# A tile's pair products as one matmul per sample in four column tiles, with the table and the first layer in the same tile

## The chip, the cores and the metric
One NeuronCore of a Trainium2 chip runs the whole program. The metric is device time in microseconds (us) of one execution; less is better. Engines are named as the profile names them: PE is TensorE (PEld its weight loads), DVE VectorE, ACT ScalarE, POOL GpSimd, SP SyncE.

## The reference
The forward pass of a recommendation model (DLRM) for 2048 samples, all in float32. Each sample has one dense vector of 128 and 26 embeddings of 128, each read from its table by an index.

```python
e = jnp.stack([tbl_0[ids[:, 0]], ..., tbl_25[ids[:, 25]]], axis=1)
combined = jnp.concatenate((dense_features[:, None, :], e), axis=1)     # (2048, 27, 128)
interactions = jnp.einsum('bfd,bgd->bfg', combined, combined)           # (2048, 27, 27)
z = jnp.concatenate((dense_features, interactions[:, iu, ju]), axis=1)  # iu, ju: upper triangle, 351 pairs
h = jnp.concatenate([z, dense_features], axis=1)                        # 607 columns
h = jnp.maximum(h @ W_top1 + b_top1, 0.0)                               # 512
h = jnp.maximum(h @ W_top2 + b_top2, 0.0)                               # 256
y = h @ W_top3                                                          # (2048, 1)
```

## The kernel before, in words
The 2048 samples are 16 tiles of 128 (`TILES`, `LAST` is 15). For each tile the 27 vectors of each sample have to stand in `feats` with their 128 features on the partitions, then every sample's 27 by 27 products are made, the 351 different ones are laid out as rows of samples (`pairs`), turned, and sent through the three layers.

Rows get into `feats` in two ways. For the nine small tables (1,000 or 1,250 rows) PE looks rows up: DVE makes a one-hot of 8 or 10 chunks of 256 samples (two tiles at once), and PE multiplies the table, held in two parts (`table_hi`, `table_lo`), by it, which is 16 or 20 matmuls (`look_up`, L623). For the others POOL issues gathers, one per table and tile (17 a tile, 18 in the first two; L352), into a ring of six slots of `rows`, and PE turns them by transposes (`turn_rows`, L634), in five chunks a tile. Both land in a ring of three PSUM banks called `side`; ACT empties the banks in the ring's order (L372, L379) and counts `side_read`. `SIDE_OF` is the list of that order, written out by `side_order`.

All engines run the same plan, unrolled: for each tile t below 15 four segments s = 0 to 3. In segment s PE turns chunk s of the rows of tile t + 1 (chunks 3 and 4 in segment 3) and does the look-ups of the next two tiles that `LOOK_AT` names: one in each segment, two in the first segment of an odd tile. Every engine works its own list in order, so a wait holds up all that is behind it on that engine; they meet at semaphores.

```python
LOOK_AT = ((0,), (1,), (2,), (3,), (4, NS), (5,), (6,), (7,))
TURNS_AT = ((0,), (1,), (2,), tuple(range(3, NC)))
```

The products (`products`, L657) of a tile come in two parts, in segments 0 and 2 (four smaller parts for tile 15). A call takes two samples of `feats`, 27 columns each, 59 from the first to the last with the gap of 5 between them, as stationary operand against the 54 columns of the same two samples, in one half of the array's columns (`tile_position`); it makes four blocks of 27 by 27, two of which mix the samples and are not read. A part has 32 such calls, and there are four PSUM banks for them, two a part. ACT copies the wanted blocks to `diag` (`read_products`, L399), four copies of 32 partitions a part. In segment 0 of the next tile DVE brings them into `table` by a transpose of 32 by 32 blocks (L515), copies a few columns (L519) and writes `pairs` (L525). PE turns these in segment 1 of that next tile (`turn_pairs`, L668), ACT copies them out (L409), and the first layer follows in segment 2 (L676 for the pairs, L678 for the dense columns), the second in segment 3 (L687), the third in segment 0 of the tile after (L695). DVE does the bias and relu of both layers (L529). One bank, `mlp`, serves the turn of the pairs and all three layers.

After tile 14 the tail does what is left of tiles 13, 14 and 15, with tile 15's first layer in the banks of the products (L749, L756), and the last results are stored.

Of the kernel before, what the change touches and what calls it, by code (L numbers as in the profile page):

```python
# [52 lines left out]
BANK_GROUPS = 8  # L53
# [9 lines left out]

HALVES = 2
HALF = P // HALVES
HALF_COLS = GS // HALVES * SLOTS

# [25 lines left out]
def parts_of(t):  # L93

    return (PART_BANKS,) * 2 if t < LAST else (1,) * 4


def part_no(t, r):
    return 2 * t + r
# [14 lines left out]


def side_order():
# [6 lines left out]
    for t in range(LAST):  # L123
        for s in range(SEGS):
            sides += [("turn", NC * (t + 1) + k) for k in TURNS_AT[s]]
            sides += [("look", v) for v in lookups_at(t, s)]
    return {side: n for n, side in enumerate(sides)}
# [11 lines left out]
def tower_program(nc, gather_ids, small_ids, dense_cols, dense_rows, small_tables, large_tables,  # L139
                  w_pairs, w_dense, w_dense2, w2, w3, b1, b2, y):  # L140
    ctx = ExitStack()
    with ctx:
# [73 lines left out]
        pairs_t_ready = sem("pairs_t_ready")  # L216
# [57 lines left out]
        def turn_bank(q):  # L274
            return side[SIDE_OF["turn", q] % SIDES]

# [80 lines left out]
        def _(act):  # L357
# [33 lines left out]
            def read_products(t, r):  # L391
                n, banks = part_no(t, r), parts_of(t)[r]
                act.wait_ge(prod_full, n + 1)
                if r == 0 and t >= 2:
                    act.wait_ge(table_made, t - 1)
                at = r * banks * BANK_GROUPS * SLOTS
                for i in range(GS):
                    part = slice(i * W, (i + 1) * W)
                    last = nc.scalar.activation(  # L399
                        diag[t % 2][part, at:at + banks * BANK_GROUPS * SLOTS]  # L400
                        .rearrange("p (k g x) -> p k g x", k=banks, g=BANK_GROUPS),
                        prod[n % 2][part, 0:banks * BANK].rearrange("p (k x) -> p k x", k=banks)
                        [:, :, 0:BANK_GROUPS * HALF_COLS]
                        .rearrange("p k (g h x) -> p k g h x", g=BANK_GROUPS, h=HALVES)[:, :, :, i % HALVES, :], ACT.Copy)
                last.then_inc(prod_read, 1)

            def copy_pairs(t, bank=mlp):
                act.wait_ge(pairs_turned, t + 1)
                nc.scalar.activation(pairs_t[:, :], bank[0:PR, 0:PC * P], ACT.Copy).then_inc(pairs_t_ready, 1)  # L409
# [41 lines left out]
            for t in range(LAST):  # L451
                for s in range(SEGS):
                    if s % 2 == 0:
                        read_products(t, s // 2)
                    if s == 0 and t >= 2:
                        copy_result(t - 2)
                    if t + 1 < TILES:
                        for k in TURNS_AT[s]:
                            empty_turn(t + 1, k)
                        if s == 1:  # L460
                            place_dense(t + 1)
                    for v in lookups_at(t, s):
                        empty_lookup(v)
                    if s == 1 and t >= 1:
                        copy_pairs(t - 1)
            read_products(LAST, 0)
            copy_result(LAST - 2)
            read_products(LAST, 1)
            copy_pairs(LAST - 1)
            read_products(LAST, 2)  # L470
            read_products(LAST, 3)
            act.wait_ge(l1_full, LAST)
            for n in range(N1):
                last = nc.scalar.activation(h1[:, n * P:(n + 1) * P], mlp[:, n * P:(n + 1) * P], ACT.Relu,
                                            bias=b1_sb[:, n:n + 1])
            last.then_inc(h1_ready, 1)
            copy_pairs(LAST, side[2])
# [6 lines left out]
            nc.scalar.activation(h2[:, 0:P], side[0][:, 0:P], ACT.Relu, bias=b2_sb[:, 0:1])\  # L484
# [4 lines left out]
        def _(dve):  # L489
# [20 lines left out]
            def make_table(t):  # L510
                dve.wait_ge(prod_read, part_no(t, len(parts_of(t)) - 1) + 1)
# [64 lines left out]
            for t in range(TILES):  # L576
                for s in range(SEGS):
# [3 lines left out]
                    if s == 0 and t >= 1:  # L581
                        make_table(t - 1)
# [18 lines left out]
        def _(pe):  # L601
# [61 lines left out]
            def turn_pairs(t, bank=mlp):  # L663
                pe.wait_ge(pairs_made, t + 1)
                if t and bank is mlp:
                    pe.wait_ge(y_ready, t)
# [151 lines left out]
```

## Time and profile before
| | |
|---|---|
| time, median of 3 runs | 381.51 us (380.93 to 382.64) |
| the profiled execution's time | 382.12 us |
| its span, first to last instruction | 380.3 us |
| mean granted clock of TensorE, as a share of full speed | 0.991 |
| PE busy | 361.1 us, 95% |
| DVE, POOL, ACT busy | 267.4, 264.2 and 212.6 us |

The span is what the trace covers; the time also has what lies before the first and after the last instruction, 1.8 us here. Each row of a view names a line (L657 is line 657 of the kernel), an engine, an operation, what is written and read, the shapes, and a count. A matmul in float32 shows as two loads and two matmuls. Matmuls overlap, so their pace is read from starts, not from durations.

### The profile page before, as it was taken

Reading aid. Unit: us, or ns where it says so; the run is one execution under the profiler, and the core shown is the slowest. Engines: PE = TensorE matmul, PEld = TensorE weight load, DVE = VectorE, ACT = ScalarE, POOL = GpSimd, SP = SyncE. Lnnn points to the kernel's source line nnn. Section 1 sums busy time; section 2 is a strip of 40 time slices with the busy share of each in tenths; the row PEclk is TensorE's granted clock in tenths of the full one; section 3 lists DMA queues with packets and bytes.
Section 4 is the critical chain, followed back from the end, with each engine's and each line's share of the span. In section 5 each row is a group of like instructions: output and inputs, shape, how many; then the busy total and the mean of one; then the engine's idle time right before and its main releaser. Section 6 shows DMA issues by size and latency. Waiting matters only on the chain.

```text
span 380.3 us, 10762 instructions
## 1 busy us (share of the span) xinstructions
PE 361.1 (95%) x4426; PEld 346.6 (91%) x4426; DVE 267.4 (70%) x757; ACT 212.6 (56%) x361; POOL 264.2 (69%) x282
## 2 busy tenths in 40 slices
PE   8998969899999999999999999999999999998997
PEld 7797859899989999899998999899998999998887
DVE  6799956868586847959486867868488685853241
ACT  3477755637375555537565573556547273755562
POOL 6778777777777777777777777777777777775000
PEclk9999978999999999999999999999999999999999
DMA  8996263332333332423233242333333332211000
GB/s 176 249 237 208 70 186 88 81 88 81 73 97 80 82 90 73 91 76 92 77 94 94 71 98 68 88 85 85 85 88 82 91 82 75 66 56 50 2 2 0
DMA packets 25318, 34.77 MB, mean 91 GB/s; under 512 B 8506, under 2 KB 19154, under 8 KB 25270
## 3 DMA queue, kind: packets, MB, share of 16 engines
q0 software_dynamic: 8768, 17.97, 18.7%
q1 hardware_dynamic: 14422, 15.96, 16.7%
q8 instruction: 35, 0.57, 0.6%
q10 hardware_dynamic: 2080, 0.15, 0.5%
q14 instruction: 13, 0.11, 0.1%
HBM read 34.05 MB, written 0.01 MB: 90 GB/s over the span
## 4 chain that ended last, share of the span: by engine, by line
PE 66%; DVE 11%; POOL 9%; ACT 6%; issue 5%; DMA 2%; DVEq 0%
PE side L623 22%; PE prod L657 14%; PE mlp L676 10%; POOL rows L352 9%; PE mlp L687 7%; PE side L634 5%; DVE table L515 5%; DVE onehot L501 4%; ACT diag L399 4%; PE mlp L678 3%; PE mlp L668 2%; ACT feats L379 2%; DMA rows<-in_tbl,ids 1%; DVE pairs L525 1%; PE mlp L695 1%
## 5 line engine op out<-in xcount | busy, mean ns | idle before, releaser
L352 POOL DMA_INDIRECT rows<-in_tbl,ids x274 | 263.4, 961 | 84.4 <-issue 80.6
L501 DVE TENSOR_SCALAR onehot<-wanted,row_no 125x256 fp32r<-125x256 int32 (+1 forms) x564 | 176.7, 385 | 20.1 <-PE side L623 12.6
L623 PE MATMUL side<-onehot,table_hi 125*128 125x256 f32 x566 | 144.6, 294 | 2.4 <-ACT feats L379 1.7
L623 PE MATMUL side<-onehot,table_lo 125*128 125x256 f32 x566 | 139.4, 284 | 0.0
L623 PEld LDWEIGHTS side<-onehot,table_hi 125*128 125x128 f32 x566 | 108.7, 192 | 5.0 <-issue 4.6
L623 PEld LDWEIGHTS side<-onehot,table_lo 125*128 125x128 f32 x566 | 108.9, 192 | 0.0
L399 ACT ACTIVATE diag<-prod 32x432 f32<-32x432 f32 (+1 forms) x136 | 68.1, 501 | 63.7 <-PE prod L657 59.2
L379 ACT ACTIVATE feats<-side 128x512 f32<-128x512 f32 (+2 forms) x80 | 78.8, 1031 | 41.2 <-PE side L634 40.8
L529 DVE TENSOR_SCALAR h<-mlp,b_sb 128x128 f32<-128x128 f32 x86 | 24.9, 346 | 78.6 <-PE mlp L678 59.5
L372 ACT ACTIVATE feats<-side 128x256 f32<-128x256 f32 x71 | 47.9, 674 | 41.4 <-PE side L623 31.6
L657 PE MATMUL prod<-feats 128*59 128x54 f32 (+1 forms) x2048 | 63.2, 219 | 1.0 <-ACT feats L379 1.0
L657 PEld LDWEIGHTS prod<-feats 128*59 128x59 f32 (+1 forms) x2048 | 58.9, 135 | 5.3 <-ACT feats L379 1.2
L676 PE MATMUL mlp<-pairs_t,w_sb 117*128 117x128 f32 x360 | 50.1, 275 | 0.0
L634 PE MATMUL side<-ident,rows 128*128 128x128 f32 x274 | 42.1, 279 | 3.3 <-DMA rows<-in_tbl,ids 3.3
L676 PEld LDWEIGHTS mlp<-pairs_t,w_sb 117*128 117x128 f32 x360 | 45.1, 191 | 0.1
L634 PEld LDWEIGHTS side<-ident,rows 128*128 128x128 f32 x274 | 31.6, 143 | 4.7 <-DMA rows<-in_tbl,ids 3.5
L515 DVE STREAM_TRANSPOSE table<-diag 128x864 f32<-128x864 f32 x16 | 32.1, 2006 | 4.5 <-ACT diag L399 4.5
L687 PE MATMUL mlp<-h,w_sb 128*128 128x128 f32 x240 | 29.3, 275 | 0.7 <-DVE h L529 0.7
L687 PEld LDWEIGHTS mlp<-h,w_sb 128*128 128x128 f32 x240 | 28.1, 192 | 0.9 <-DVE h L529 0.9
L678 PE MATMUL mlp<-dense,w_sb 128*128 128x128 f32 x120 | 23.2, 274 | 0.0
L678 PEld LDWEIGHTS mlp<-dense,w_sb 128*128 128x128 f32 x120 | 18.2, 191 | 0.0
L618 PE MATMUL side<-onehot,feats 125*128 125x256 f32 x64 | 16.2, 411 | 1.0 <-DVE onehot L501 0.9
(57 smaller groups left out, 149.9 us busy)
## 6 DMA issues: line engine op xcount, KB each, us to landing
wanted<-in_small_ids SPq DMA_DIRECT2D x63, 128.0 KB
rows<-in_tbl,ids POOLq DMA_INDIRECT x274
feats<-in_tbl SPq DMA_DIRECT2D x7, 448.0 KB
dense<-in_dense_rows SPq DMA_DIRECT2D x16, 64.0 KB, 3.9
w_sb<-in_w_pairs SPq DMA_DIRECT2D x1, 702.0 KB
table<-in_tbl SPq DMA_DIRECT2D x1, 560.0 KB
w_sb<-in_tbl SPq DMA_DIRECT2D x1, 560.0 KB
w_sb<-in_w SPq DMA_DIRECT2D x1, 512.0 KB
```

Source lines behind the costliest of these rows:

```text
L352: gp.indirect_dma_start(rows[:, q % SLOTS_OF_ROWS, f * D:(f + 1) * D], None, large_tables[g + f], bass.IndirectOffsetOnAxis(ap=ids[:, t, g ...
L372: nc.scalar.activation(slot_of_pair(v), look_bank(v)[:, 0:BS].rearrange("d (j b x) -> d j b x", j=JT, x=2), ACT.Copy)\
L379: nc.scalar.activation(slots_of(t, 1 + NS + g, m), turn_bank(q)[:, 0:m * P].rearrange("d (f b x) -> d f b x", f=m, x=2), ACT.Copy)\
L399: last = nc.scalar.activation(diag[t % 2][part, at:at + banks * BANK_GROUPS * SLOTS] .rearrange("p (k g x) -> p k g x", k=banks, g=BANK_GR ...
L501: made = nc.vector.tensor_scalar(onehot[v % 2][:, c - row_nos_at(h), :], wants, row_no[:, c:c + 1], None, ALU.is_equal)
L515: nc.vector.transpose(by_row[:, :, 0:SLOTS].rearrange("p i j -> p j i"), diag[t % 2][:, :].rearrange("p (n j) -> p j n", j=SLOTS)).then_in ...
L623: last = nc.tensor.matmul(look_bank(v)[:, 0:BS], part_of(part, k)[:, c * D:(c + 1) * D], onehot[v % 2][:, c, :], start=(c == 0 and part is ...
L634: last = nc.tensor.transpose(turn_bank(q)[:, f * P:(f + 1) * P], rows[:, q % SLOTS_OF_ROWS, f * D:(f + 1) * D], ident[:, :])
L657: last = nc.tensor.matmul(prod[m % 2][h * HALF:h * HALF + own, to:to + HALF_COLS], half[:, 0:own], half.rearrange("d (s w) -> d s w", w=W) ...
L676: nc.tensor.matmul(mlp[:, n * P:(n + 1) * P], w1_sb[0:PR, c * H1 + n * P:c * H1 + (n + 1) * P], pairs_t[:, c * P:(c + 1) * P], start=(c == ...
L678: last = nc.tensor.matmul(mlp[:, n * P:(n + 1) * P], w1_sb[:, PC * H1 + n * P:PC * H1 + (n + 1) * P], dense[t % DENSE][:, :], start=False, ...
L687: last = nc.tensor.matmul(mlp[:, n * P:(n + 1) * P], w2_sb[:, c * H2 + n * P:c * H2 + (n + 1) * P], h1[:, c * P:(c + 1) * P], start=(c == ...
```

## The change
Products: a call now takes one sample, 27 columns against the same 27 (32 stationary columns in tiles 0 and 1), in one of four column tiles of 32. A tile has 128 calls in one part at the start of segment 0, into two banks; tile 15 has two parts of one bank. The blocks that mixed samples are gone. ACT copies a bank as one block of 128 partitions by 432 columns, two copies a tile.

Order: DVE makes the table in segment 0 of the same tile, behind the relu of the first layer of the tile before; PE turns the pairs at the end of segment 2 (`PAIRS_AT`), into a bank of the ring `side` in place of `mlp`, and does the first layer at the end of segment 3. The second layer of a tile is in segment 1 of the next, the third in segment 2 ahead of the pairs. In the tail only the second and third layer of tile 14 and the products and layers of tile 15 are left. The adding of the two dense weight parts and the waits for the weights come a tile earlier.

```diff
-BANK_GROUPS = 8
+BANK_GROUPS = 16
...
-HALVES = 2
-HALF = P // HALVES
-HALF_COLS = GS // HALVES * SLOTS
...
-    return (PART_BANKS,) * 2 if t < LAST else (1,) * 4
-
-
-def part_no(t, r):
-    return 2 * t + r
+    return (PART_BANKS,) if t < LAST else (1,) * PART_BANKS
...
+PAIRS_AT = 2
...
             sides += [("turn", NC * (t + 1) + k) for k in TURNS_AT[s]]
             sides += [("look", v) for v in lookups_at(t, s)]
+            if s == PAIRS_AT:
+                sides.append(("pairs", t))
+    sides.append(("pairs", LAST))
     return {side: n for n, side in enumerate(sides)}
...
+        def pairs_bank(t):
+            return side[SIDE_OF["pairs", t] % SIDES]
+
+        def tail_l2_bank(n):
+            return side[(SIDE_OF["pairs", LAST] + 1 + n) % SIDES]
...
-            def read_products(t, r):
-                n, banks = part_no(t, r), parts_of(t)[r]
-                act.wait_ge(prod_full, n + 1)
+            def read_products(t, r=0):
+                act.wait_ge(prod_full, t + r + 1)
                 if r == 0 and t >= 2:
                     act.wait_ge(table_made, t - 1)
-                at = r * banks * BANK_GROUPS * SLOTS
-                for i in range(GS):
-                    part = slice(i * W, (i + 1) * W)
-                    last = nc.scalar.activation(
-                        diag[t % 2][part, at:at + banks * BANK_GROUPS * SLOTS]
-                        .rearrange("p (k g x) -> p k g x", k=banks, g=BANK_GROUPS),
-                        prod[n % 2][part, 0:banks * BANK].rearrange("p (k x) -> p k x", k=banks)
-                        [:, :, 0:BANK_GROUPS * HALF_COLS]
-                        .rearrange("p k (g h x) -> p k g h x", g=BANK_GROUPS, h=HALVES)[:, :, :, i % HALVES, :], ACT.Copy)
+                columns = BANK_GROUPS * SLOTS
+                for k in range(parts_of(t)[r]):
+                    last = nc.scalar.activation(diag[t % 2][:, (r + k) * columns:(r + k + 1) * columns],
+                                                prod[(t + r) % 2][:, k * BANK:k * BANK + columns], ACT.Copy)
                 last.then_inc(prod_read, 1)
...
-            def copy_pairs(t, bank=mlp):
+            def copy_pairs(t):
                 act.wait_ge(pairs_turned, t + 1)
-                nc.scalar.activation(pairs_t[:, :], bank[0:PR, 0:PC * P], ACT.Copy).then_inc(pairs_t_ready, 1)
+                nc.scalar.activation(pairs_t[:, :], pairs_bank(t)[0:PR, 0:PC * P], ACT.Copy).then_inc(side_read, 1)
...
             for t in range(LAST):
                 for s in range(SEGS):
-                    if s % 2 == 0:
-                        read_products(t, s // 2)
-                    if s == 0 and t >= 2:
-                        copy_result(t - 2)
-                    if t + 1 < TILES:
-                        for k in TURNS_AT[s]:
-                            empty_turn(t + 1, k)
-                        if s == 1:
-                            place_dense(t + 1)
+                    if s == 0:
+                        read_products(t)
+                    for k in TURNS_AT[s]:
+                        empty_turn(t + 1, k)
+                    if s == 1:
+                        place_dense(t + 1)
                     for v in lookups_at(t, s):
                         empty_lookup(v)
-                    if s == 1 and t >= 1:
-                        copy_pairs(t - 1)
+                    if s == PAIRS_AT:
+                        copy_pairs(t)
+                        if t >= 1:
+                            copy_result(t - 1)
             read_products(LAST, 0)
-            copy_result(LAST - 2)
             read_products(LAST, 1)
-            copy_pairs(LAST - 1)
-            read_products(LAST, 2)
-            read_products(LAST, 3)
-            act.wait_ge(l1_full, LAST)
-            for n in range(N1):
-                last = nc.scalar.activation(h1[:, n * P:(n + 1) * P], mlp[:, n * P:(n + 1) * P], ACT.Relu,
-                                            bias=b1_sb[:, n:n + 1])
-            last.then_inc(h1_ready, 1)
-            copy_pairs(LAST, side[2])
+            copy_pairs(LAST)
...
             def make_table(t):
-                dve.wait_ge(prod_read, part_no(t, len(parts_of(t)) - 1) + 1)
+                dve.wait_ge(prod_read, t + len(parts_of(t)))
...
-                    if s == 0 and t >= 1:
-                        make_table(t - 1)
+                    if s == 0:
                         if t == 1:
+                            dve.wait_ge(w_in, 5 * 16)
+                        if t >= 1:
+                            finish_first_layer(t - 1)
+                        make_table(t)
+                        if t == 0:
                             dve.wait_ge(w_dense_in, 32)
                             nc.vector.tensor_tensor(w1_sb[:, PC * H1:], w1_sb[:, PC * H1:], h1[:, :], ALU.add)\
                                 .then_inc(w1_ready, 1)
-                            dve.wait_ge(w_in, 5 * 16)
-                    if s == 2 and 1 <= t < LAST:
-                        finish_first_layer(t - 1)
-                    if s == 3 and 1 <= t < LAST:
+                    if s == 1 and t >= 1:
                         finish_second_layer(t - 1)
-            make_table(LAST)
-            finish_second_layer(LAST - 1)
...
+            def products(t, r=0):
+                m = t + r
+                if t == 2:
...
-                own = HALF if t == 0 else TWO
-                banks = parts_of(t)[r]
-                for k in range(banks):
+                own = W if t < 2 else SLOTS
+                for k in range(parts_of(t)[r]):
                     for g in range(BANK_GROUPS):
-                        for h in range(HALVES):
-                            at = t % FEAT_TILES * FT + (((r * banks + k) * BANK_GROUPS + g) * HALVES + h) * TWO
-                            half = feats[:, at:at + HALF]
-                            to = k * BANK + g * HALF_COLS
-                            last = nc.tensor.matmul(prod[m % 2][h * HALF:h * HALF + own, to:to + HALF_COLS],
-                                                    half[:, 0:own],
-                                                    half.rearrange("d (s w) -> d s w", w=W)[:, :, 0:SLOTS],
-                                                    start=True, stop=True, tile_position=(0, h * HALF))
+                        for i in range(GS):
+                            n = ((r + k) * BANK_GROUPS + g) * GS + i
+                            at = t % FEAT_TILES * FT + n // 2 * TWO + n % 2 * W
+                            to = k * BANK + g * SLOTS
+                            last = nc.tensor.matmul(prod[m % 2][i * W:i * W + own, to:to + SLOTS],
+                                                    feats[:, at:at + own], feats[:, at:at + SLOTS],
+                                                    start=True, stop=True, tile_position=(0, i * W))
                 last.then_inc(prod_full, 1)
...
-            def turn_pairs(t, bank=mlp):
+            def turn_pairs(t):
                 pe.wait_ge(pairs_made, t + 1)
...
+                pe.wait_ge(side_read, SIDE_OF["pairs", t] - SIDES + 1)
+                for c in range(PC):
+                    last = nc.tensor.transpose(pairs_bank(t)[0:PR, c * P:(c + 1) * P], pairs[:, c * PR:(c + 1) * PR],
+                                               ident[:, :])
+                last.then_inc(pairs_turned, 1)
+
+            def first_layer(t):
+                pe.wait_ge(side_read, SIDE_OF["pairs", t] + 1)
+                if t:
                     pe.wait_ge(y_ready, t)
-                for c in range(PC):
-                    last = nc.tensor.transpose(bank[0:PR, c * P:(c + 1) * P], pairs[:, c * PR:(c + 1) * PR], ident[:, :])
-                last.then_inc(pairs_turned, 1)
-
-            def first_layer(t):
-                pe.wait_ge(pairs_t_ready, t + 1)
...
             for t in range(LAST):
                 for s in range(SEGS):
-                    if s % 2 == 0:
-                        products(t, s // 2)
-                    if s == 0 and t >= 2:
-                        third_layer(t - 2)
-                    if t + 1 < TILES:
-                        for k in TURNS_AT[s]:
-                            turn_rows(t + 1, k)
+                    if s == 0:
+                        products(t)
+                    for k in TURNS_AT[s]:
+                        turn_rows(t + 1, k)
                     for v in lookups_at(t, s):
                         look_up(v)
-                    if t == 1 and s == 1:
-                        pe.wait_ge(w1_ready, 1)
-                        pe.wait_ge(w_in, 5 * 16)
                     if s == 1 and t >= 1:
-                        turn_pairs(t - 1)
-                    if s == 2 and t >= 1:
-                        first_layer(t - 1)
-                    if s == 3 and t >= 1:
                         second_layer(t - 1)
+                    if s == PAIRS_AT:
+                        if t >= 1:
+                            third_layer(t - 1)
+                        turn_pairs(t)
+                    if s == 3:
+                        if t == 0:
+                            pe.wait_ge(w1_ready, 1)
+                            pe.wait_ge(w_in, 5 * 16)
+                        first_layer(t)
 
             products(LAST, 0)
-            third_layer(LAST - 2)
             products(LAST, 1)
-            turn_pairs(LAST - 1)
-            products(LAST, 2)
-            products(LAST, 3)
-            first_layer(LAST - 1)
+            second_layer(LAST - 1)
...
-            pe.wait_ge(prod_read, part_no(LAST, 3) + 1)
+            pe.wait_ge(prod_read, TILES + 1)
...
-            turn_pairs(LAST, side[2])
-            second_layer(LAST - 1)
-            pe.wait_ge(pairs_t_ready, TILES)
+            turn_pairs(LAST)
+            pe.wait_ge(side_read, SIDE_OF["pairs", LAST] + 1)
...
-                    last = nc.tensor.matmul(side[n][:, 0:P], w2_sb[:, c * H2 + n * P:c * H2 + (n + 1) * P],
+                    last = nc.tensor.matmul(tail_l2_bank(n)[:, 0:P], w2_sb[:, c * H2 + n * P:c * H2 + (n + 1) * P],
```

## Rows read from the trace of the kernel before
**Rows 1.** The page's first part: busy us, share of the span, instructions.
```profile
PE 361.1 (95%) x4426; PEld 346.6 (91%) x4426; DVE 267.4 (70%) x757; ACT 212.6 (56%) x361; POOL 264.2 (69%) x282
```
**Rows 2.** Windows, tiles 2 to 13: busy (instructions) of PE, PEld, DVE, ACT, POOL; clock, DMA, GB/s.
```profile
82.54:345.13 262.59, 257.55 (x3313) 250.46 (x3312) 191.87 (x556) 147.41 (x246) 198.52 (x211) 1.00 0.33 82
```
**Rows 3.** Waits of POOL: us in total, times, longest.
```profile
POOL rows L352 <- PE side L634: 2.7, 9, 0.3
```
**Rows 4.** Timeline, the last gather: start us, us.
```profile
348.52 0.94 POOL L352 DMA_INDIRECT rows<-in_tbl,ids  x1 [0.30 <-PE side L634]
```
**Rows 5.** DMA view of 350.0 to 350.6, the gathers' queue: packets, MB, share.
```profile
q0 software_dynamic: 30, 0.07, 38.3%
```
**Rows 6.** Timeline of PE in the tail: start us, us.
```profile
356.10 0.71 PE L634 MATMUL side<-ident,rows 128*128 128x128 f32 x5
...
365.33 0.94 PE L676 MATMUL mlp<-pairs_t,w_sb 117*128 117x128 f32 x6
...
369.01 1.06 PE L749 MATMUL prod<-dense,w_sb 128*128 128x128 f32 x8
...
372.45 2.84 PE L756 MATMUL prod<-pairs_t,w_sb 117*128 117x128 f32 x24
```
**Rows 7.** Groups by line and shape: busy us, mean ns of one, idle before.
```profile
L399 ACT ACTIVATE diag<-prod 32x432 f32<-32x432 f32 x120 | 62.7, 522 | 60.6 <-PE prod L657 56.3 <-issue 3.2
L657 PE MATMUL prod<-feats 128*59 128x54 f32 x1920 | 59.0, 218 | 0.0
L657 PEld LDWEIGHTS prod<-feats 128*59 128x59 f32 x1920 | 55.0, 135 | 3.9 <-issue 0.2
...
L687 PEld LDWEIGHTS mlp<-h,w_sb 128*128 128x128 f32 x240 | 28.1, 192 | 0.9 <-DVE h L529 0.9
...
L657 PEld LDWEIGHTS prod<-feats 128*64 128x64 f32 x128 | 3.9, 138 | 1.3 <-ACT feats L379 1.2
```
**Rows 8.** Timeline of PE, one part of products in tile 5.
```profile
157.39 1.94 PE L657 MATMUL prod<-feats 128*59 128x54 f32 x64
```
**Rows 9.** Windows, products alone: busy (matmuls), busy (loads), clock; tiles 5, 0, 1, 5.
```profile
157.40:159.10 1.70, 1.70 (x62) 1.70 (x64) 1.00 0.27 77
37.47:39.30 1.83, 1.83 (x62) 1.83 (x64) 1.00 0.27 83
58.30:59.20 0.90, 0.90 (x18) 0.90 (x20) 0.50 0.36 107
...
157.38:157.40 0.02, 0.01 (x2) 0.01 (x2) 1.00 0.00 0
```
**Rows 10.** The page's DMA parts: a queue's packets, MB, share; an issue's KB, us to landing.
```profile
q8 instruction: 35, 0.57, 0.6%
...
ids<-in_gather_ids ACTq DMA_DIRECT2D x1, 9.0 KB, 1.8
```
**Rows 11.** Waits of 157.4 to 201.1 us, two tiles.
```profile
PEld mlp L668 <- DVE pairs L525: 0.8, 1, 0.8
...
PEld side L623 <- issue: 0.4, 1, 0.4
```
**Rows 12.** Timeline of DVE in tiles 5 and 7: start us, us.
```profile
165.44 1.13 DVE L529 TENSOR_SCALAR h<-mlp,b_sb 128x128 f32<-128x128 f32 x4 [3.16 <-PE mlp L678]
...
195.27 2.49 DVE L501 TENSOR_SCALAR onehot<-wanted,row_no 125x256 fp32r<-125x256 int32 x8 [1.25 <-PE side L623]
197.68 2.03 DVE L515 STREAM_TRANSPOSE table<-diag 128x864 f32<-128x864 f32 x1
...
200.47 1.13 DVE L501 TENSOR_SCALAR onehot<-wanted,row_no 125x256 fp32r<-125x256 int32 x4
```
**Rows 13.** The chain in order of time, one look-up of 16 matmuls: start us, us.
```profile
159.92 1.91 PE side L623 x16
```
**Rows 14.** The turn of the pairs (L668): what PE's idle time before it waited for.
```profile
  DVE w_sb L585: 2.7, 2
```
**Rows 15.** Windows, 50 to 60 us, columns as in rows 2.
```profile
50.00:60.00 10.00, 6.67 (x67) 6.38 (x68) 6.57 (x22) 3.21 (x5) 7.56 (x9) 0.66 0.44 123
```

More of the change, by code:

```diff
@@ L215, in tower_program @@
         pairs_turned = sem("pairs_turned")
-        pairs_t_ready = sem("pairs_t_ready")
         l1_full = sem("l1_full")
@@ L483, in _ @@
             act.wait_ge(tail_l2_full, 1)
-            nc.scalar.activation(h2[:, 0:P], side[0][:, 0:P], ACT.Relu, bias=b2_sb[:, 0:1])\
+            nc.scalar.activation(h2[:, 0:P], tail_l2_bank(0)[:, 0:P], ACT.Relu, bias=b2_sb[:, 0:1])\
                 .then_inc(tail_h2_ready[0], 1)
@@ L597, in _ @@
             dve.wait_ge(tail_l2_full, 2)
-            finish(h2, side[1][:, 0:P], b2_sb, 1).then_inc(tail_h2_ready[1], 1)
+            finish(h2, tail_l2_bank(1)[:, 0:P], b2_sb, 1).then_inc(tail_h2_ready[1], 1)
         @block.tensor
@@ L636, in turn_rows @@
                 last.then_inc(turn_full, 1)
-            def products(t, r):
-                m = part_no(t, r)
-                if t == 2 and r == 0:
+            def products(t, r=0):
+                m = t + r
+                if t == 2:
                     pe.wait_ge(pads_ready, 2 * FEAT_TILES)
@@ L661, in products @@
                 last.then_inc(prod_full, 1)
-            def turn_pairs(t, bank=mlp):
+            def turn_pairs(t):
                 pe.wait_ge(pairs_made, t + 1)
-                if t and bank is mlp:
-                    pe.wait_ge(y_ready, t)
+                pe.wait_ge(side_read, SIDE_OF["pairs", t] - SIDES + 1)
                 for c in range(PC):
-                    last = nc.tensor.transpose(bank[0:PR, c * P:(c + 1) * P], pairs[:, c * PR:(c + 1) * PR], ident[:, :])
+                    last = nc.tensor.transpose(pairs_bank(t)[0:PR, c * P:(c + 1) * P], pairs[:, c * PR:(c + 1) * PR],
+                                               ident[:, :])
@@ L669, in turn_pairs @@
                 last.then_inc(pairs_turned, 1)
             def first_layer(t):
-                pe.wait_ge(pairs_t_ready, t + 1)
+                pe.wait_ge(side_read, SIDE_OF["pairs", t] + 1)
+                if t:
+                    pe.wait_ge(y_ready, t)
                 pe.wait_ge(dense_in[t % DENSE], 16 * (t // DENSE + 1))
```

## The prediction
> **What bounds the kernel now.** Read in this order. First the busy table: PE has 95% of the span and no other engine more than 70% [rows 1]. An average hides stages, so next the steady stretch, from the first products of tile 2 to those of tile 14, which is six pairs of tiles: 262.59 us, 43.77 us a pair, of which PE is idle 5.04 us in all, 0.84 a pair [rows 2]. There PE sets the pace. The same row shows the second limit: POOL issues 211 gathers in that stretch, one per 1.245 us, so the 34 gathers of a pair of tiles take 42.3 us, only 1.4 us less than PE needs. POOL hardly ever waits for PE (nine waits, 2.7 us [rows 3]); its last gather starts at 348.52 [rows 4] and 30 packets of its queue move between 350.0 and 350.6 [rows 5]. PE turns those rows at 356.10 [rows 6]. So PE is about 5.5 us behind POOL at the end; PE made faster gains at most that and the 2.7 us before it must wait for rows. The tail after 356.10 is 24.2 us of PE, ACT and DVE in turn.
>
> **The edit that decides: the product matmuls.** A part is 64 matmuls (32 calls, each two loads and two matmuls) in 1.94 us, the last lasting 0.218, so one starts every 27.4 ns [rows 7, 8]; with the change of array shape before and after, a part costs PE about 1.97 us, a pair of tiles four parts, 7.9 us. After it a tile has 128 calls, 256 matmuls, in one burst, at a pace s to be found; P = 256 s.
>
> What sets 27.4? Loads of 59, 64 and 128 columns take 135, 138 and 192 ns [rows 7]: 0.83 ns a column, two cycles at 2.4 GHz, so 59 columns take 49 ns of loading. Two matmuls, one in each column half, take 54.8 ns together: the two halves load at the same time, and a round costs one load plus 5 ns. The 64-wide ones of tile 0 fit: 62 in 1.83 us, 29.5 ns; and at half clock 18 in 0.90 us, 50 ns [rows 9]. Nearly doubled by the clock, and longer with the width, so the array sets the pace, not the issue of instructions. The first burst shows the issue: two loads and two matmuls started within 20 ns [rows 9].
>
> With 27 columns a load is 22.5 ns and a round 28 ns. The trace shows two column tiles at once, never four. If four run, s is 7 ns and P 1.8 us (2.1 if the 5 ns belong to each two); if two at a time, 14 ns and 3.6; if a matmul cannot start faster than now whatever its width, 27.4 and 7.0. These are the bounds. I take 7 ns, because the nearest row has both tiles loading at full rate side by side and the issue with room to spare.
>
> The Trainium skill (TensorEngine Tiling (Array Packing), Instruction Overhead) speaks against this: a matmul costs about 60 cycles however few columns it has, so no tiling should be taken from a dimension already small. That is 25 ns at 2.4 GHz, and by it, as an estimate, P would be 6.4 us. The two starts within 20 ns [rows 9] speak against it across tiles; it is the third rival below.
>
> **Instruction fetch.** Queue q8 brings 0.57 MB in 35 packets [rows 10]: 16 KB each, and 64 bytes for each of PE's 8,852 loads and matmuls, so a block is 256 instructions. The change adds 2,048 loads and as many matmuls, 0.26 MB. At 7 ns a matmul, a burst eats a block in 0.9 us, against 3.5 at the present pace. A small transfer takes 1.8 us to land and a packet 1.0 us of an engine (0.6% of 16 engines' span over 35) [rows 10], so a fetch is some 1.8 to 2.8 us. If PE has only two blocks in hand, a burst waits once, 0.9 to 1.9 us, and P is 2.7 to 3.7 us even with four tiles; with more in hand it waits for nothing. No burst shown is long enough to tell. The Trainium skill (Runtime: NRT & Kernel Launch, Instruction fetch mechanics) gives PE room for eight blocks of 16 KB, by which P stays 1.8; the block size agrees with 0.57 MB in 35 packets.
>
> **Waits removed and added.** Before, PE waits once a pair for the pairs table (0.8) and once for ACT, which is late after four product copies (0.4) [rows 11]: 1.2 us, both gone. The turn of the pairs now comes more than 8 us after the products; ACT reads them in two copies of 432 columns (0.52 each by the same copy on 32 partitions [rows 7]), not eight, and DVE needs 2.8 (197.68 to 200.47 [rows 12]).
>
> DVE's order makes a new wait, in each odd tile. When the first look-up of its first segment ends (195.27), DVE makes a one-hot (2.4), then the relu of the first layer (1.0, as at 165.44), the table (2.8), and only then the next one-hot (2.5) [rows 12]: 8.7 us. PE in that time has a look-up of 20 matmuls (2.4) and of 16 (1.9 and a switch of 0.1 [rows 13]), the second layer (16 at 0.115, 1.8) and two turns of 0.4 [rows 6]: 7.0. So PE waits some 1.7 to 1.9 us; I take 1.8. Even tiles have slack: one look-up fewer stands ahead of the table.
>
> The pairs also take a place in the ring of three side banks; ACT empties them in 0.5 us while PE still turns rows and looks up for 2.4, so this costs nothing; with that cover gone it would be the 0.5. SP's and POOL's queues keep their order; y's store and the dense load only get their signals at other points of the tile.
>
> So a pair of tiles costs PE 43.77 - 7.9 - 1.2 + 1.8 + 2 (P + 0.24) = 37.0 + 2P: 40.6 at P = 1.8, 44.2 at 3.6. At 40.6 PE is faster than POOL's 42.3 and waits for rows.
>
> **Start.** The table of tile 0 and its first layer move forward, into a stretch where PE waits for rows anyway (to 53.4). The wait of 2.7 us for table and weights goes [rows 14]; by tile 14 PE has done one first layer (3.6) and one third (0.5) more than now. About +1.0 us on tile 14's start, less what the products give.
>
> **Tail.** Tile 14 has no look-ups: from its start PE needs P + 4.5 to the last turn (now 345.13 to 356.10, 11.0). From the last turn: turn 0.5, first layer 3.6 (365.33 to 369.01), products P + 0.2, last half read 0.6, table 2.8, pairs turned and copied 1.0 = P + 8.7; second layer and dense products (2.7) hide behind reading and table. Before, the same way is 356.10 to 372.45, 16.35 [rows 6]. From 372.45 to the end, 7.85, is the same work.
>
> **The sum.** If P = 1.8: the rows come 2.7 us earlier than now, so the last turn is at 350.6 - 2.7 + 0.3 = 348.2; plus 10.5 plus 7.85 = 366.6. PE then idles in tile 14, and in the stretch from 50 to 60 us, where it stood idle for 3.3, the granted clock was 0.66 on average [rows 15], that is 6.8 us at half clock, 3.4 lost if PE had been busy; I take a bit under half of that, 1.5: 368.1. The execution's time is 382.12 at a span of 380.3, so 1.8 more: 370. The median of the runs is 381.51, 0.6 below the profiled one. P up to 2.9 gives the same within 2 us, since POOL binds.
>
> **The rivals.**
> 1. Two tiles at a time, or four with the fetch wait: P about 3.6. A pair is 44.2, 0.4 over now; tile 14 starts at 345.1 + 1.0 + 2.6 = 348.7, last turn 356.8, plus 12.3 plus 7.85 = 376.9, time 379. For it: only two tiles have been seen at once, and nothing shows blocks in hand. Against: PE's loads do overlap fully. Around it each us of P is worth 15 us.
> 2. Slower, through the fetch wait with two tiles at a time: P 4.4, 45.8 a pair, time 391. It decides from 15 ns a matmul on (P 3.8), where the time is that of now.
> 3. Slower, through a fixed pace: 27.4 ns a matmul, P 7.0, 51.0 a pair, time 430. For it: nothing in the trace starts a steady row of matmuls faster. Against: the pace doubles with the clock.
>
> **How the numbers follow.** Forecast 0.44, rival 1 0.36, rivals 2 and 3 0.10 each. Within 0.5% (1.9 us, about what a measurement of this kernel can tell from none) lies a part of rival 1. Faster: 0.44 + 0.22 of rival 1 = 0.66; same 0.10; slower: 0.04 of rival 1 and the two others, 0.24. Predicted 370. The range goes from 366 (no loss by the clock, and 2.5 us for the tail's terms) up to 388, which takes in rival 1 with 9 us for waits not seen; about 0.17 is left out above. The forecast's own range is 366 to 375.
>
> **What would show it.** L657's line as 4,096 matmuls, a tile's burst of 256 in about 2 us; a burst of 3.6 speaks for rival 1, evenly at 14 ns for two tiles, with one gap for the fetch. A pair of tiles at 42.3 to 42.6 and PE waiting on "DMA rows"; a wait of about 1.8 us for a one-hot in odd tiles unless rows are later still; the last gather near 346 without waits for PE; 18 us from last turn to end. The forecast is wrong if a burst takes over 3 us, or if PE waits for DVE in even tiles too.

## The result, and the profile after
The changed kernel takes 422.84 us, median of 10 runs (419.58 to 426.45), against 380.79 us before (380.06 to 382.64, 10 runs): a ratio of 1.107, 95% interval 1.104 to 1.111. It is slower by 42 us; the forecast was 370, with 366 to 388 as its range. The profiled execution took 419.02 us, with a span of 417.2.

The page of the kernel after, its busy table, the queue that brings code, the shares of the chain that ended last, and the groups of the products (columns as in [rows 7]):
```profile
PE 357.9 (86%) x6474; PEld 340.0 (82%) x6474; DVE 268.0 (64%) x761; ACT 161.6 (39%) x253; POOL 264.9 (63%) x282
...
q8 instruction: 51, 0.84, 0.8%
...
PE 68%; DVE 20%; issue 10%; ACT 0%; POOL 0%; DVEq 0%; POOLq 0%
...
L641 PE MATMUL prod<-feats 128*27 128x27 f32 (+1 forms) x4096 | 48.4, 193 | 32.2 <-issue 28.7
L641 PEld LDWEIGHTS prod<-feats 128*27 128x27 f32 (+1 forms) x4096 | 41.4, 104 | 38.0 <-issue 34.0
```
PE fell from 95% to 86% of a longer span. Ahead of the products PE stands idle for 32.2 us, beside 48.4 of work on them, and what ended most of that idle time, 28.7 us, is "issue": nothing that another engine signals. On the chain "issue" has 10%.

Next the same stretch as [rows 2], first products of tile 2 to first products of tile 14: windows of PE (busy, clock, DMA share, GB/s), then PE's waits inside it and POOL's over the run (us in total, times, longest).
```profile
90.73:384.34 293.61, 257.13 (x4850) 0.97 0.29 73
```
```profile
PE prod L641 <- issue: 20.4, 11, 2.7
PE side L608 <- DVE onehot L487: 11.1, 6, 2.1
```
```profile
POOL rows L354 <- PE side L619: 33.1, 13, 6.1
```
A pair of tiles takes 293.61 / 6 = 48.9 us, where it took 43.77 [rows 2]. Of the 36.9 us by which the span grew, this stretch has 31.0, the start ahead of it 8.2 (90.73 for 82.54), and the end is 2.3 shorter (32.9 for 35.2 us). PE is busy as long as before (257.1 us for 257.6 [rows 2]), though its products take 10 us less, because the rest runs in part at a lower clock; and it waits more, for code and for one-hots. POOL, the limit of the forecast, waits for PE 33.1 us where it waited 2.7 [rows 3].

One burst of products, in tile 4: the timeline of PE (start us, us), windows of its parts, and the code queue in the DMA view of 144.4 to 145.6 (packets, MB, share).
```profile
142.30 1.89 PE L641 MATMUL prod<-feats 128*27 128x27 f32 x202
146.73 0.66 PE L641 MATMUL prod<-feats 128*27 128x27 f32 x54 [2.54 <-issue]
```
```profile
142.30:142.55 0.25, 0.25 (x34) 1.00 0.03 12
142.55:144.00 1.45, 1.45 (x195) 1.00 0.42 110
```
```profile
q8 instruction: 1, 0.02, 5.1%
```
The first 202 matmuls start within 1.70 us, 8.4 ns each, and the first 34 a little faster (0.25 us, 7.4 each). Then PE does nothing for 2.5 us, in which one packet of code moves, and the last 54 follow at once. The last one starts at 147.20, 4.9 us after the first.

Not every burst keeps this pace. Windows of the first run of matmuls in tiles 7 and 8 (columns as in [rows 2]):
```profile
209.95:213.64 3.69, 3.30 (x256) 2.79 (x256) 0.00 (x0) 0.00 (x0) 2.77 (x4) 1.00 0.51 113
237.81:239.67 1.86, 1.86 (x223) 1.86 (x223) 1.13 (x4) 0.00 (x0) 0.03 (x1) 1.00 0.37 94
```
Tile 8 starts one every 8.3 ns, tile 7 one every 14.4 on average, at full clock and with no wait for code. Ahead of their gap the bursts of tiles 4, 6, 8, 10, 12 and 14 run at 8.3 to 9.1 ns, those of tiles 2, 3, 5, 7, 9 and 13 at 13 to 15. In the slow ones three or four of POOL's gathers run meanwhile, in the fast ones at most one; no run separates this from what else differs between the tiles, so the cause of the slow pace stays open.

The tail, timeline of PE:
```profile
394.50 0.71 PE L619 MATMUL side<-ident,rows 128*128 128x128 f32 x5
...
399.18 2.25 PE L641 MATMUL prod<-feats 128*27 128x27 f32 x242
403.52 0.30 PE L641 MATMUL prod<-feats 128*27 128x27 f32 x14 [2.10 <-issue]
```
From the last turn (394.50) to the end of the span it is 22.7 us, 1.5 less than before.

### The profile page after: what moved, and what is told of

Read it like the earlier page. It is cut to its first block, busy times and chain, and to the rows that moved or that the text cites. A ratio compares the mean times of both kernels' runs of the same rounds, so it can differ in the third digit from the quotient of the medians.

```text
span 417.2 us, 14756 instructions
## 1 busy us (share of the span) xinstructions
PE 357.9 (86%) x6474; PEld 340.0 (82%) x6474; DVE 268.0 (64%) x761; ACT 161.6 (39%) x253; POOL 264.9 (63%) x282
## 4 chain that ended last, share of the span: by engine, by line
PE 68%; DVE 20%; issue 10%; ACT 0%; POOL 0%; DVEq 0%; POOLq 0%
PE side L608 27%; DVE onehot L487 12%; PE prod L641 11%; PE mlp L661 10%; PE side L619 6%; DVE table L501 4%; PE mlp L672 3%; PE mlp L663 3%; PE side L603 3%; PE mlp L680 2%; DVE h L515 2%; PE side L650 1%; DVE table_lo L493 1%; PE side L687 1%; PE prod L735 1%
## 5 line engine op out<-in xcount | busy, mean ns | idle before, releaser
L608 PE MATMUL side<-onehot,table_hi 125*128 125x256 f32 x566 | 153.1, 305 | 16.1 <-DVE onehot L487 14.0
L608 PE MATMUL side<-onehot,table_lo 125*128 125x256 f32 x566 | 147.6, 296 | 1.2 <-issue 1.2
L608 PEld LDWEIGHTS side<-onehot,table_hi 125*128 125x128 f32 x566 | 115.6, 204 | 21.8 <-DVE onehot L487 13.7
L608 PEld LDWEIGHTS side<-onehot,table_lo 125*128 125x128 f32 x566 | 115.8, 205 | 1.4 <-issue 1.4
L374 ACT ACTIVATE feats<-side 128x256 f32<-128x256 f32 x71 | 46.6, 657 | 88.0 <-PE side L608 81.2
L641 PE MATMUL prod<-feats 128*27 128x27 f32 (+1 forms) x4096 | 48.4, 193 | 32.2 <-issue 28.7
L641 PEld LDWEIGHTS prod<-feats 128*27 128x27 f32 (+1 forms) x4096 | 41.4, 104 | 38.0 <-issue 34.0
L399 ACT ACTIVATE diag<-prod 128x432 f32<-128x432 f32 x32 | 15.4, 529 | 121.2 <-PE prod L641 121.2
L672 PE MATMUL mlp<-h,w_sb 128*128 128x128 f32 x240 | 30.4, 281 | 0.0
L603 PE MATMUL side<-onehot,feats 125*128 125x256 f32 x64 | 14.8, 384 | 1.0 <-DVE onehot L487 0.9
```

The costliest lines, as they stand in the source:

```text
L374: nc.scalar.activation(slot_of_pair(v), look_bank(v)[:, 0:BS].rearrange("d (j b x) -> d j b x", j=JT, x=2), ACT.Copy)\
L608: last = nc.tensor.matmul(look_bank(v)[:, 0:BS], part_of(part, k)[:, c * D:(c + 1) * D], onehot[v % 2][:, c, :], start=(c == 0 and part is ...
L641: last = nc.tensor.matmul(prod[m % 2][i * W:i * W + own, to:to + SLOTS], feats[:, at:at + own], feats[:, at:at + SLOTS], start=True, stop= ...
L672: last = nc.tensor.matmul(mlp[:, n * P:(n + 1) * P], w2_sb[:, c * H2 + n * P:c * H2 + (n + 1) * P], h1[:, c * P:(c + 1) * P], start=(c == ...
```

## Experiments
All ran beside the kernel before, at 379.8 to 380.4 us. The question of the first four is where the 42 us lie: in the burst, in VectorE's order, or in the order as a whole.

**Products in two pieces.**
```diff
-                    if s == 0: products(t)
+                    if s == 0: products(t, 0)
                     turn_rows(...); look_up(first)
+                    if s == 0: products(t, 1)
```


> The kernel after, a tile's 256 product matmuls in two pieces of 128, the second behind the first look-up. Theory (late code): a gap comes where 256 loads and matmuls have been used up in less time than the next block takes to come, 2.8 to 3.8 us from the block boundary before it; a piece of 256 instructions has slow ones before it, so PE's waits at the products by 'issue' fall from 28.7 us in 15 gaps to under 10 us, and the time from 423 to 395 to 407. Rival (each burst in four column tiles costs one gap of about 2 us, whatever its length): 31 bursts, about 60 us of gaps, time 445 to 455.

389.8 us (1.028 of before, 1.024 to 1.031). Waits of PE:
```profile
PE side L612 <- DVE onehot L491: 14.4, 10, 4.9
PE prod L645 <- issue: 6.2, 5, 2.4
```
Same matmuls, same instructions, one break: the wait for code goes from 28.7 to 6.2 us, the time falls by 33 us, more than expected. The rival would have doubled the gaps. The one-hot waits are still there. The 33 us are more than the 22.5 of these waits; the clock is the likely part of the rest, as from tile 2 to tile 14 it is now 1.00 (windows of PE) where it was 0.97:
```profile
85.10:355.80 270.70, 254.18 (x4850) 1.00 0.34 80
```

**The relu and the one-hots ahead of the table.** VectorE's list, in short:
```diff
-  s == 0: one_hots; finish_first_layer(t - 1); make_table(t)
+  s == 0: finish_first_layer(t - 1); one_hots
+  s == t % 2, behind its one_hot: make_table(t)
```


> The kernel after, VectorE's relu of the first layer ahead of the one-hots (beside the products) and, in odd tiles, the table behind the next segment's one-hot. Theory (the order on VectorE makes the wait in odd tiles): PE's wait for one-hots, 14.0 us in 8 times, falls under 3 us, time 423 to 407 to 413; the gaps at the products stay at 26 to 31 us. Rival (the wait moves to the pairs table or to the second layer, which come later now): time within 3 us of 423.

402.94 us (1.058, 1.053 to 1.062). Waits of PE:
```profile
PE prod L645 <- issue: 22.1, 15, 2.4
PE side L612 <- DVE onehot L491: 7.3, 4, 4.1
PE side L612 <- ACT feats L385: 4.4, 4, 1.1
```
The place of the wait is confirmed and the wait halved; some of it turned into a wait for ACT. The 20 us are more than what these rows lost, and part of them is the code, which waited 6.6 us less, at other points of the bursts. What the remaining 11 us are is not settled.

**Four column tiles in the old order.** The kernel before, with only its products changed and a part a segment.
```diff
-    return (PART_BANKS,) * 2 if t < LAST else (1,) * 4
+    return (1,) * 4
-  nc.tensor.matmul(prod[..][h * HALF:..], half[:, 0:own], half.rearrange(..)[:, :, 0:SLOTS], tile_position=(0, h * HALF))
+  nc.tensor.matmul(prod[..][i * W:i * W + own, ..], feats[:, at:at + own], feats[:, at:at + SLOTS], tile_position=(0, i * W))
```


> The kernel before in its own order, its products alone changed: a matmul a sample in four column tiles, 64 matmuls at the start of each of the four segments of a tile (128 loads and matmuls, so never a whole block in one burst). Theory (four tiles at once at 7 to 8.5 ns a matmul, gaps only by late code): 8 bursts of 0.55 us and a switch of 0.1 a pair of tiles, 5.2 in place of 7.9, a pair 40.7 if PE alone set it, so POOL's 42.3 binds: time 366 to 375, gaps at the products under 4 us in all. Rival (one gap a burst): 62 gaps of about 2 us, time over 420.

374.0 us (0.986, 0.982 to 0.990): 1.4% less than before, little but clear of the noise, and the only version here that does not lose. Windows of PE from tile 2 to tile 14, and of the products alone in two pieces (matmuls, loads, clock):
```profile
80.11:337.54 257.43, 252.86 (x4849) 1.00 0.35 83
```
```profile
142.70:143.25 0.55, 0.55 (x63) 0.55 (x64) 1.00 0.62 136
130.58:131.37 0.79, 0.78 (x63) 0.67 (x64) 1.00 0.02 5
```
No wait for code is left at the products; a pair takes 42.9 us, just above POOL's 42.3, and POOL waits for PE only 2.4 us in the whole run. The starts of a piece of 64 take 0.55 us, 8.6 ns a matmul, but in many pieces about 0.8; what holds those up is not settled. So four column tiles are a gain, when they come in short bursts.

**The old products in the new order.**
```diff
-                    if s == 0: products(t)            # 128 calls of 27 columns
+                    if s == 0: products(t, 0); products(t, 1)   # before's, 64 calls in two column halves
```


> The kernel after in its order, with the products of the kernel before (two column halves, 128 matmuls at 27.4 ns in one burst of 3.5 us, 256 loads and matmuls). Theory (the order alone costs the one-hot wait and little else): 37.0 + 2 x 3.94 = 44.9 us a pair, time 381 to 388, one-hot waits 10 to 15 us, no gaps over 1 us at the products. Rival (the order has a cost of its own that the sum lacked, at the start, in the tail or by the clock): over 393.

406.78 us (1.070, 1.068 to 1.073): the theory fell. The new order with the old products, whose copies ACT now makes eight in a row, costs 27 us. Waits of PE, then windows of PE (its clock is the column after the instructions):
```profile
PE side L623 <- DVE onehot L502: 18.0, 8, 3.8
PE side L623 <- ACT feats L389: 6.4, 7, 0.9
```
```profile
86.35:369.06 282.71, 263.76 (x3313) 0.97 0.32 76
122.71:124.00 1.29, 1.29 (x10) 0.98 0.30 75
124.00:127.40 3.40, 3.40 (x18) 0.51 0.34 88
```
A pair takes 47.1 us, 2.2 more than the sum. The one-hot is (18.0 - 3.8) / 7 = 2.0 us late in an odd tile, not 1.8, and ACT, with eight copies of products in a row, is late for its other banks (6.4 us). And PE's wait for the one-hot that ends at 122.71 is followed, 1.3 us later, by 3.4 us of granted clock at half.

**The wait filled.** The run before this one, with 16 matmuls of the identity where PE waits for the one-hot.
```diff
+                    if s == 2 and t % 2: fill(t, 8)
                     for v in lookups_at(t, s): look_up(v)
```


> The run with the old products in the new order, with 8 products of the identity matrix (16 matmuls, 1.9 us) on PE ahead of the look-up that waits 2.3 us for a one-hot in each odd tile; they go to a bank that is read by then. Theory (the wait costs a second time, by about 3.4 us at half clock behind it, seen in some tiles): the one-hot is ready no sooner, but the granted clock rises from 0.966 to 0.98 or more and the time falls from 406.8 to 396 to 403. Rival (the half clock has another cause, or the filling only lengthens PE's work): 406 to 410, clock as it was.

400.73 us (1.054, 1.050 to 1.057), with 13 us of useless work added to PE. Timeline and windows of PE:
```profile
120.63 1.95 PE L704 MATMUL prod<-ident 128*128 128x128 f32 x16
122.91 0.39 PE L623 MATMUL side<-onehot,table_hi 125*128 125x256 f32 x1 [0.33 <-DVE onehot L502]
```
```profile
86.53:362.61 276.08, 267.65 (x3409) 1.00 0.30 78
```
The one-hot comes no sooner, but the clock is at 1.00 in the whole stretch, which is 6.6 us shorter. So a wait of PE here can cost a second time, behind it, by the clock. Not every wait does: with two pieces the clock was 1.00 in this stretch in spite of waits of 1.3 to 1.7 us, and in the kernel after half clock follows three of the eleven waits for code in it and three of the six for one-hots.

**The code moved by half a block.**
```diff
-            stay_awake(6)
+            stay_awake(6 + 32)
```


> The kernel after with 32 more products of the identity matrix near its start: 64 loads and 64 matmuls, 128 instructions, half a block. Theory (gaps stand at block boundaries): in the bursts of tiles 4, 8 and 12, where the gap came behind 202, 223 and 244 matmuls, it now comes 64 earlier, behind 138, 159 and 180; in that of tile 6 (148 before) behind 212, since the boundary at 84 has slow code ahead of it. Rival (a gap comes after so much quick work in a burst): the same places as before, 202, 148, 223, 244. Time within 6 us of 423.

422.77 us, one run. Timeline of PE in the bursts of tiles 4, 6 and 8:
```profile
145.69 1.36 PE L641 MATMUL prod<-feats 128*27 128x27 f32 x138
147.47 1.19 PE L641 MATMUL prod<-feats 128*27 128x27 f32 x118 [0.42 <-issue]
...
194.34 1.97 PE L641 MATMUL prod<-feats 128*27 128x27 f32 x212
198.50 0.56 PE L641 MATMUL prod<-feats 128*27 128x27 f32 x44 [2.18 <-issue]
...
243.09 1.52 PE L641 MATMUL prod<-feats 128*27 128x27 f32 x159
247.43 1.01 PE L641 MATMUL prod<-feats 128*27 128x27 f32 x97 [2.81 <-issue]
```
138, 212 and 159 matmuls, and 180 in tile 12: every gap stands where the count of instructions put it, to the matmul. It belongs to a place in the code, not to the burst, the array or the data.

**Every product twice.**
```diff
+                            for _ in range(2):
                                 last = nc.tensor.matmul(prod[m % 2][...], ...)
```


> The kernel after with every product matmul done twice, 512 in a burst, four blocks of code. Theory (each block but the first comes 2.8 to 3.8 us after the boundary before it, and is eaten in 1.1): three gaps of 1.7 to 2.7 us a burst, bursts of 9 to 13 us, PE's issue waits at the products 80 to 120 us, time 490 to 525. Rival (one gap a burst): 2.2 us more a burst, time 453 to 462.

553.16 us, one run, above what was expected. One burst of 512 matmuls, timeline of PE, and its waits:
```profile
237.81 1.58 PE L642 MATMUL prod<-feats 128*27 128x27 f32 x148
242.12 1.80 PE L642 MATMUL prod<-feats 128*27 128x27 f32 x128 [2.73 <-issue]
245.57 1.80 PE L642 MATMUL prod<-feats 128*27 128x27 f32 x128 [1.65 <-issue]
249.03 1.57 PE L642 MATMUL prod<-feats 128*27 128x27 f32 x108 [1.65 <-issue]
```
```profile
PE prod L642 <- issue: 99.0, 49, 4.2
```
A gap after every 128 matmuls (256 loads and matmuls, one block), about three a burst. From one restart to the next it is 3.45 us here, 3.7 to 4.0 in others: that is what a block costs to bring, while PE is through with it in 1.8 or less. The bursts were foreseen; the granted clock, 0.858 over the run, was not, and it is the likely part of what lies above 525.

**Four pieces in the new order.** One piece of 64 before the first turns, one between the halves of the first look-up, two in the second segment; relu first, the table behind the second segment's one-hot.
```diff
-    return (PART_BANKS,) if t < LAST else (1,) * PART_BANKS
+    return (1,) * PIECES
...
-                    if s == 3: first_layer(t)
+                    if s == (PAIRS_AT if t == LAST - 1 else 3): first_layer(t)
```


> The order of the kernel after, with a tile's products in four pieces of 64 matmuls (beside the first turns and the halves of a look-up), the relu ahead of the one-hots, the table behind the second segment's one-hot, and in tile 14 the first layer ahead of the last turns. Theory (what cost the time is late code and VectorE's order, and both are gone): gaps by issue at the products under 5 us, one-hot waits under 6 us, POOL's gathers set the pace, last gather at 347 to 349, 18 to 20 us from the last turn to the end, time 365 to 371. Rival (the new order loses by itself, as the run with the old products in it did): 380 or more.

389.17 us (1.024, 1.021 to 1.027): the theory, that late code and VectorE's order as it was written were all, fell. Waits of PE from tile 2 to tile 14, then DVE and PE around one:
```profile
PE side L629 <- DVE onehot L491: 8.0, 9, 1.2
PE side L629 <- ACT feats L382: 3.3, 3, 1.1
```
```profile
117.57 1.93 DVE L505 STREAM_TRANSPOSE table<-diag 128x864 f32<-128x864 f32 x1 [1.99 <-ACT diag L400]
...
120.78 3.31 DVE L491 TENSOR_SCALAR onehot<-wanted,row_no 125x256 fp32r<-125x256 int32 x11
```
```profile
123.88 0.39 PE L629 MATMUL side<-onehot,table_hi 125*128 125x256 f32 x1 [1.09 <-DVE onehot L491]
```
PE no longer waits for code in this stretch. A pair takes 44.9 us, 2.0 more than with pieces of the same size in the old order. These two waits are 11.3 / 6 = 1.9 a pair, where the old order waits 3.9 / 6 = 0.65, mostly for rows and one-hots; another 0.7 is that more of the pieces run at the slow pace (products busy 43.9 us for 39.9). DVE stands idle until the last piece is read, makes the table, and is late with the next one-hot.

**The table and the pairs one place later.**
```diff
-  s == 1: one_hot; make_table(t); finish_second_layer(t - 1)
+  s == 2: one_hot; finish_second_layer(t - 1); make_table(t)
-  s == 2: turn_pairs(t) behind third_layer      +  s == 3: turn_pairs(t) behind turn_rows
```


> The run in four pieces, with the table one place later on VectorE (behind the one-hot of the last look-up and the relu of the second layer) and the turn of the pairs behind the last turns, so that the table hides behind PE's third segment. Theory (the four pieces missed their time by one-hots queued behind the table, 0.8 to 1.1 us a tile, and by little else): one-hot waits fall from 9.9 to under 4 us, a pair of tiles from 45.0 to 42.3 to 43.3, time 389 to 370 to 378. Rival (the wait moves to the pairs): PE waits for the pairs table 0.5 us or more in each tile, time 383 or more.

397.09 us (1.044, 1.041 to 1.047). Waits of PE:
```profile
PE side L675 <- DVE pairs L519: 9.9, 14, 2.5
PE side L633 <- ACT feats L384: 5.3, 13, 1.6
```
The one-hot waits went, to 0.9 us at that line, and over the run the same sum came back as waits for the pairs, so the rival's time came. Its half microsecond in each tile did not: from tile 2 to tile 14 PE waits 3.4 us for pairs in ten waits, and a pair takes 44.7 us, 0.3 less than with the table one place earlier. The other 6.5 us of these waits, and the loss in time, lie ahead of tile 2 (89.8 us for 85.1) and behind the start of tile 14 (35.5 for 32.9). In both places tried inside one tile, either the one-hot or the pairs come late.

## Why the prediction was wrong, by its own steps
**The pace of the products** was right where a burst runs freely: four column tiles run at once, at 8.4 ns a matmul (7.4 in the first 34) for the 7 that was taken. In six of the twelve tiles of the stretch it was 13 to 15 ns on average, as the prediction had it for two tiles at a time, though each such burst starts at the quick pace. The Trainium skill (TensorEngine Tiling (Array Packing), Instruction Overhead) states an overhead of about 60 cycles a matmul, as an estimate 25 ns at 2.4 GHz; here the measurement decides, 202 matmuls in 1.70 us.

**The step that failed is "Instruction fetch".** It had the mechanism, two blocks in hand, the block of 256 and one wait a burst, and left it out of the forecast, in which P, the cost of a tile's products, is 1.8 us. Its bound was too low as well: it took a fetch as 1.8 to 2.8 us from a small transfer and one packet, and a wait as 0.9 to 1.9. A block takes 3.45 to 4.0 us, and the waits were 1.9 us on average over the run, up to 2.7. A tile's products then cost (36.61 of work + 20.4 of waits) / 12 = 4.75 us, where the sum had P + 0.24 = 2.04; the first figure is the products' busy time in the stretch, after and before (busy and instructions of PE and PEld):
```profile
90.73:384.34 293.61, 36.61 (x3073) 31.19 (x3073) 0.97 0.29 73
82.54:345.13 262.59, 46.65 (x1536) 43.53 (x1536) 1.00 0.33 82
```
Of the 2.7 us between them 1.7 is the fetch and 1.0 the pace. By the prediction's own sum a pair is 36.5 + 2 x 4.75 = 46.0 us (the 0.24 is in the 4.75), and 48.9 was measured. The Trainium skill (Runtime: NRT & Kernel Launch, Instruction fetch mechanics) gives PE room for eight blocks and says that crossing a boundary is mostly hidden; here it is not, 28.7 us in 15 gaps. Another sentence of that section of the Trainium skill, that the memory is only two blocks, agrees with a gap after each block of a burst of four.

**The rest of the pair.** The one-hot wait was forecast at 1.7 to 1.9 us in each odd tile, and is 11.1 / 6 = 1.85; even tiles wait for no one-hot, as forecast. What the sum did not have is the clock behind waits, for code or for one-hots, which it charged to tile 14 alone. Windows of PE in the kernel after, behind the gap of tile 3's burst:
```profile
117.75:118.10 0.35, 0.35 (x16) 0.64 0.55 176
118.10:121.30 3.20, 3.20 (x19) 0.51 0.18 47
121.30:122.30 1.00, 1.00 (x11) 1.00 0.23 66
```
3.2 us at half clock lose 1.6 us. A mean of 0.97 over 293.6 us loses 7 to 10 us; what PE does beside the products, 1,777 matmuls in both kernels, is busy 220.5 us (257.13 - 36.61) for 210.9 before (257.55 - 46.65), 9.6 more. That is 1.6 a pair, over half of the 2.9 that the sum is short. Another 0.4 is waiting that was never there to remove: the sum takes out 1.2 us a pair, from rows of the weight loads [rows 11], where PE is idle for 0.84 in all [rows 2]. The rest is not resolved.

**The start** was to be 1.0 later, and 1.6 more by the true cost (two tiles at 4.75 for 3.94); it is 8.2 later. PE waits 2.9 us for one-hots in it, and of the 2.7 us that were to go [rows 14] about 1.4 never were: it is one wait, counted on PE (1.2) and on its loads (1.4). The rest is not resolved; the granted clock was 0.89 from 60.3 to 90.7, but also from 52.0 to 82.5 before. **POOL as the bound** fell with P: at 48.9 us a pair PE sets the pace again. **The tail** was P + 8.7 + 7.85 from the last turn; with a burst of 4.6 (399.18 to 403.82) that is 21.2, and 22.7 was measured, at a granted clock of 0.92 (1.00 before), which is 1.8 us. **The rivals:** the nearest in time (fixed pace, 430) had the wrong mechanism. The first and the second had the fetch wait, with four tiles (P 3.6, 379 us) and with two (P 4.4, 391); the second came nearest to the cost of the products, and both lacked what the order and the clock cost.

**The order** was costed at its waits and a gain of 1.2 us a pair. The runs show that moving the table, the pairs and the first layer into the products' own tile costs more than it gives: 27 us with the old products, and 15 us with the new ones in four pieces, against pieces of the same size in the old order. Before, PE waited in the stretch 3.8 us for pairs and 1.2 for ACT, and for no one-hot.

## What to carry to other kernels
When an edit multiplies instructions that each take a few nanoseconds, count the code: a burst longer than one block needs the next block in less time than it takes to bring, and the same work in pieces with slower work between them waits little or not at all. Move a stage closer to its consumer only after adding up what the engine that makes it has queued around it, and allow, behind a wait of PE, for the half clock that can follow.

## What the runs showed of the hardware
- A block of PE's code, 16 KB, takes 3.45 to 4.0 us to come when PE does nothing but eat code; a wait for it shows as "issue", at a place that the count of instructions sets.
- Four column tiles of 27 start a matmul every 7.4 ns at the head of a burst and every 8.4 over 202, where two column tiles of 59 took 27.4 [rows 8]. In other tiles the same burst runs at 13 to 15 ns, for a reason that is open.
- After some waits of PE of 1.7 to 2.2 us the granted clock stood at one half (0.50 or 0.51) for 3.2 to 3.4 us; with the wait filled by useless matmuls it stayed at 1.00.
